# Moving side jobs behind the score pairs in an attention and expert layer

**Trace summary.** How to read it: one execution, slowest core, us unless ns; L and a number is a source line. 1 busy time by engine, 2 the same in 40 slices (tenths; PEclk the granted TensorE clock), 3 DMA queues, 4 the chain that set the end, 5 groups by cost and what they waited for, 6 DMA issues and landing times.

```text
span 1463.1 us, 19932 instructions
## 1 busy us (share of the span) xinstructions
PE 1397.1 (95%) x7882; PEld 710.8 (49%) x7882; DVE 929.7 (64%) x1050; ACT 679.9 (46%) x849; POOL 1186.8 (81%) x534
## 2 busy tenths in 40 slices
PE   5899999999999999999999999999999999987998
PEld 4454545454454545454445454544545454443555
DVE  5666666666666665666666666666666666584544
ACT  5354444444444445444444444544445444453332
POOL 1299899898989898989989898989898999975232
PEclk8799999999999999999999999999999999998999
DMA  7010101010100101010101010000101010000000
GB/s 189 1 44 1 44 1 44 1 44 1 30 15 9 37 1 44 1 44 1 44 1 44 1 43 1 23 23 1 44 1 44 1 44 1 1 0 1 8 8 15
DMA packets 27279, 32.93 MB, mean 23 GB/s; under 512 B 3755, under 2 KB 14643, under 8 KB 27187
## 3 DMA queue, kind: packets, MB, share of 16 engines
q1 hardware_dynamic: 27042, 31.67, 9.1%
q10 hardware_dynamic: 144, 0.00, 0.0%
HBM read 5.31 MB, written 1.05 MB: 4 GB/s over the span
## 4 chain that ended last, share of the span: by engine, by line
PE 76%; DVE 13%; POOL 4%; ACT 4%; issue 3%; DMA 0%; SPq 0%; POOLq 0%; ACTq 0%; DVEq 0%
PE ps L1137 26%; PE ps L1060 13%; DVE peak_parts L870 7%; PE ps L1113 6%; PE ps L1119 6%; PE ps L1116 6%; PE ps L1039 5%; POOL acc L789 4%; PE ps L1042 2%; PE ps L442 2%; PE ps L1161 2%; DVE ps L890 2%; PE ps L424 2%; PE ps L443 2%; PE ps L1150 2%
## 5 line engine op out<-in xcount | busy, mean ns | idle before, releaser
L789 POOL TENSOR_TENSOR acc<-acc,probs 128x1024 f32<-128x1024 f32 x448 | 1065.4, 2378 | 124.1 <-ACT probs L738 68.8
L870 DVE TENSOR_REDUCE peak_parts<-ps 128x2 f32<-128x1024 f32 x512 | 622.6, 1218 | 365.8 <-PE ps L1060 362.1
L738 ACT ACTIVATE probs<-ps 128x1024 f32<-128x1024 f32 x512 | 496.6, 1022 | 455.7 <-PE ps L1119 375.7
L1137 PE MATMUL ps<-probs,v_sb 128*64 128x512 f32 x2048 | 502.0, 606 | 0.0
L1137 PEld LDWEIGHTS ps<-probs,v_sb 128*64 128x64 f32 x2048 | 124.4, 136 | 212.8 <-issue 170.2
L1113 PE MATMUL ps<-q_hi,d_swap_hi 64*128 64x512 f32 x512 | 201.7, 394 | 0.0
L1113 PE MATMUL ps<-q_hi,d_hi 64*128 64x512 f32 x512 | 201.5, 394 | 0.0
L1116 PE MATMUL ps<-q_lo,d_hi 64*128 64x512 f32 x512 | 200.2, 391 | 0.0
L1119 PE MATMUL ps<-q_hi,d_lo 64*128 64x512 f32 x512 | 200.1, 391 | 0.0
L1116 PE MATMUL ps<-q_lo,d_swap_hi 64*128 64x512 f32 x512 | 200.0, 391 | 0.0
L1119 PE MATMUL ps<-q_hi,d_swap_lo 64*128 64x512 f32 x512 | 199.9, 390 | 0.0
(11 more groups left out here) (150 smaller groups left out, 1204.7 us busy)
## 6 DMA issues: line engine op xcount, KB each, us to landing
k_swap_hi<-k_hi SPq DMA_DIRECT2D x64, 128.0 KB, 2.3
d_swap_hi<-d_hi SPq DMA_DIRECT2D x64, 128.0 KB, 2.3
d_swap_lo<-d_lo SPq DMA_DIRECT2D x64, 128.0 KB, 2.3
probs<-in_L_ffn_w_dram SPq DMA_DIRECT2D x2, 512.0 KB, 5.2
shifts<-shift_sb SPq DMA_DIRECT2D x64, 2.0 KB
out_dram<-probs SPq DMA_DIRECT2D x4, 256.0 KB, 2.3
x_in<-in_L_attn_x_dram SPq DMA_DIRECT2D x1, 960.0 KB, 9.3
probs<-in_L_attn_wq_dram SPq DMA_DIRECT2D x1, 512.0 KB, 4.8
```

Of the source, the lines that this page charges most:

```text
L738: act.activation(probs[:, kt % PROBS, :], ps[:, 2 * place:2 * place + 2, :].rearrange("p a b -> p (a b)"), ACT.Exp, scale=SCALE).then_inc( ...
L789: pool.tensor_tensor(total, total if kt > 1 else probs[:, 0, :], probs[:, kt % PROBS, :], ALU.add).then_inc(added, 1)
L870: dve.tensor_reduce(peak_parts[:, :, i // STRETCHES, i % STRETCHES], ps[:, bank:bank + 2, :], AX.X, ALU.max).then_inc(peak_free, 1)
L1137: mm = pe.matmul(ps[at:at + HEAD_DIM, PV_BANK, :], v_sb[:, p, chunk_of(kt) * HEAD_DIM:(chunk_of(kt) + 1) * HEAD_DIM], probs[:, kt % PROBS, ...
```

**Old kernel.**

| what | value |
|---|---|
| median of 3 runs | 1469.3 us (1463.69 to 1469.81) |
| profiled execution, time / span | 1464.93 us / 1463.1 us |
| mean granted TensorE clock | 0.981 of full speed |
| TensorE busy | 1397.1 us, 95% |
| GpSimd busy | 1186.8 us, 81% |
| VectorE busy | 929.7 us, 64% |
| ScalarE busy | 679.9 us, 46% |
| TensorE busy from 640 to 800 us | 157.08 of 160 us, clock 1.00 |
| L870, maximum of a pair, VectorE, x512 | 1218 ns each |
| L890, one part of the reciprocal, VectorE, x128 | 947 ns each |
| L1060 second matmuls (two at once) | 504 ns each |

**Computes.**

```python
h = _layernorm(x) * (1 + ca) + sa                 # x: 2048 x 128
xq, xk, xv = h @ wq.T, h @ wk.T, h @ wv.T         # each reshaped to 16 heads x 2048 x 64
scores = einsum('bhid,bhjd->bhij', xq, xk) * SCALE
scores = softmax(scores, axis=-1)
out = einsum('bhij,bhjd->bhid', scores, xv)       # back to 2048 x 1024
x = x + ga * (out @ wo.T)
h = _layernorm(x) * (1 + cb) + sb
x = x + gb * ffn(h)                               # 8 experts, top 2, and a shared one
```

**Change tried.** Within a place the order of the jobs changes: the sum is put ahead of the pair as before, but q, k, v, out and shift now come behind the pair. "out" moves from place 23 to 27 and the second v from 23 to 27. The reciprocals move to places 6, 7, 9, 11 (even half) and 10, 12, 15, 19 (odd half), the scaling to 13 and 21. ScalarE's copy of the high part of the keys is issued in the place of "step k", one place earlier, and "low k" is at 18 and 22. Waits move with the order: the wait for `mid_ready` goes from the shift to the next counted job, and the first pair of a unit waits on VectorE for the peak to be read.

```diff
 LONG_JOBS = (
-    {3: ("q", 0), 6: ("sum", 0), 15: ("k", 0), 19: ("k", 1), 23: ("out", 0), 25: ("shift", 0)},
-    {3: ("q", 1), 7: ("v", 0), 10: ("sum", 0), 23: ("v", 1), 25: ("shift", 0)},
+    {3: ("q", 0), 15: ("k", 0), 19: ("k", 1), 25: ("shift", 0), 27: ("out", 0)},
+    {3: ("q", 1), 7: ("v", 0), 25: ("shift", 0), 27: ("v", 1)},
 )
+SUM_PLACES = (6, 10)
 
 LOW_PLACES = (
-    {4: ("low q", 0), 16: ("step k", 0), 17: ("low k", 0), 20: ("step k", 1), 21: ("low k", 1)},
+    {4: ("low q", 0), 16: ("step k", 0), 18: ("low k", 0), 20: ("step k", 1), 22: ("low k", 1)},
     {4: ("low q", 1)},
 )
 INVERSES = 4
 SCALE_PLACES = (
-    {7: ("inv", 0), 8: ("inv", 1), 10: ("inv", 2), 11: ("inv", 3), 12: ("scale", 0)},
-    {10: ("inv", 0), 11: ("inv", 1), 14: ("inv", 2), 16: ("inv", 3), 17: ("scale", 0)},
+    {6: ("inv", 0), 7: ("inv", 1), 9: ("inv", 2), 11: ("inv", 3), 13: ("scale", 0)},
+    {10: ("inv", 0), 12: ("inv", 1), 15: ("inv", 2), 19: ("inv", 3), 21: ("scale", 0)},
 )
...
     places = [[] for _ in range(4 * PAIRS)]
-    for place, (kind, i) in LONG_JOBS[half].items():
-        if sums if kind in ("sum", "out") else pairs if kind == "shift" else project:
-            places[place].append((kind, i))
+    if sums:
+        places[SUM_PLACES[half]].append(("sum", 0))
     if pairs:
         for i in range(EARLY_PAIRS, PEAK_PAIRS):
             places[2 * (i - EARLY_PAIRS) + 1].append(("pair", i))
     if early:
         for i in range(EARLY_PAIRS):
             places[2 * (PEAK_PAIRS - EARLY_PAIRS + i) + 1].append(("pair", i))
+
+    for place, (kind, i) in LONG_JOBS[half].items():
+        if sums if kind == "out" else pairs if kind == "shift" else project:
+            places[place].append((kind, i))
...
-                                if kind == "low k":
+                                if kind == "step k":
                                     round_step(Job(jobs_at(t) + (local - 1)), i, 1 - p, head * 2 + (3 + i))
...
                 dve.wait_ge(peak_full, pairs_earlier + 1)
+                if i == 0 and not (isinstance(target_unit, int) and target_unit == 0):
+
+                    dve.wait_ge(peak_ready, target_unit)
...
+            def after_out(heads_done):
+
+                if heads_done is not None:
+                    pe.wait_ge(mid_ready, heads_done)
...
-            def turn_shift(job, target_unit, head_before):
+            def turn_shift(job, target_unit):
 
                 pe.wait_ge(job_free, job.earlier)
-                if head_before is not None:
-
-                    pe.wait_ge(mid_ready, head_before)
                 pe.wait_ge(peak_ready, target_unit + 1)
```

More of the change, by code:

```diff
@@ L1181, in _ @@
                 if kind == "shift":
-                    turn_shift(job, 0, None)
+                    turn_shift(job, 0)
                 jobs += kind in COUNTED
@@ L1196, in body @@
             def body(t):
-                local = 0
+                local, heads_out = 0, None
                 for p, half, head, unit, plan in units(t):
@@ L1209, in body @@
                                 job = Job(jobs_at(t) + local)
+                                if kind in COUNTED:
+                                    after_out(heads_out)
+                                    heads_out = None
                                 if kind in ("q", "k", "v"):
@@ L1220, in body @@
                                     project(head - 1, job)
+                                    heads_out = head
                                 if kind == "shift":
-                                    turn_shift(job, unit + 1, head if half == 0 and not first else None)
+                                    turn_shift(job, unit + 1)
                                 if kind in ("turn", "logits"):
```

**After the run.** Change in run time: -1.7%.

The changed kernel takes 1441.9 us (median of 4, 1441.6 to 1444.8) against 1467.5 us before (median of 4): ratio 0.9829, 95% interval 0.9804 to 0.9854. It is 1.7% faster; the forecast was no change (1467 us, 1452 to 1479).

A forecast was written before the change was run, and what follows sets the result against it. The prediction took TensorE's idle time and the length of its own stream to bound the attention loop. Its terms, -17 + 21 - 3, were summed to about +1 us: no change, 1467 us, range 1452 to 1479.

The forecast's parts named there:

- What bounds the kernel: Attention loop: TensorE sets the time, idle only some 20 us from 160 to 1280 us; GpSimd and VectorE have slack.
- The wait for the shift: TensorE's wait on VectorE for the peak ahead of the shift, 7.3 us, expected to vanish behind the next pair.
- The wait of the pair: TensorE's 5.8 us wait for the score maximum; expected to shrink in part, perhaps a few tenths left at place 13 each head.
- The waits for the keys' low part: TensorE's waits ahead of the outputs' projection (3.4 us) and a key projection (3.4 us), both expected to vanish.
- The price of the new order, +21 us: Scores directly behind a full-float32 job take 0.43 us, not 0.23: 0.20 us for seven jobs in each of 15 heads.
- the other outcome: The dearer order costs nothing and the waits alone give 1450 us; any faster result had chance 0.30.
- my own 3 us for the shift: Added cost: the shift loses one change of kind against its pair, perhaps 0.1 us in each of 31 units.
- -17: Expected gain of about 17 us from TensorE's waits on VectorE, which total 19.9 us.

**Why the prediction was wrong.**

**What bounds the kernel: right.** The forecast was that TensorE sets the time in the attention loop and that only its idle time and the length of its own stream count. From 160 to 1120 us it was busy for 942.5 of 960 us before and for 960.0 after. But part of that stream, too, was time lost to VectorE, as the last step below shows.

**The wait for the shift: right, and slightly small.** I said that this wait, 7.3 us, would vanish behind the next pair, with 0.1 us more in each unit. With the shift alone moved, the kernel took 1457.2 us against 1468.5 on the same chip, and each unit was 0.31 us shorter, 0.25 by the wait and 0.06 by the order.

**The wait of the pair, the cheap product whose maximum VectorE takes: I forecast that a part would stay; all of it went.** I had reckoned that two maxima and two reciprocals, 4.3 us of VectorE, don't fit into 4.1 us of TensorE. In the kernel after, the first reciprocal is done ahead of that stretch (place 6); VectorE then works through maxima and reciprocals in turn and has a pause of 0.36 us behind the scaling, and no pair waits. This part is also worth more than its wait: with the old places of the reciprocals in the otherwise new kernel the time was 1458.1 us against 1441.9, because in the new order VectorE's backlog reaches the pair at place 15 too, which the key projection used to cover. The new order needs the new places. The reverse does not hold: with the projections back ahead of their pairs and the new places kept, the time was 1447.8 us.

**The waits for the keys' low part: right.** I forecast that 3.4 + 3.4 us would vanish, and neither wait is in the trace after. With the earlier copy alone undone, a pause of some 0.12 us for the low part came back ahead of the second key projection, too short to be listed; the even half took 0.19 us more and the kernel 1446.2 us.

**The price of the new order, +21 us: the step that failed.** I charged 0.20 us for each of seven jobs of a head, since scores directly behind a float32 matmul take 0.43 us in place of 0.23. They do: the mean of the scores' first matmuls rose from 394 to 417 ns. What I overlooked is the next pair. In the old kernel a pair behind two score tiles took 0.43 us, and I read that as its price. It was VectorE: two score tiles last 1.4 us and the maximum 1.22 us, so the release came too late for the pair's weights to be loaded while the last score matmuls ran. A job between pair and scores gives VectorE one microsecond more, and the pair takes 0.23. With the maximum over half the columns, every pair behind scores took 0.23 us and the old kernel ran in 1415.8 us, 52.7 us less, where its listed waits of pair and shift come to 13 us. With this slack in place the new order does cost 0.20 us per job, as I had charged, and old and new kernel are level (1415.8 and 1417.0 us). So the charge was right only where VectorE isn't late, and in this kernel it was given back in full: 0.20 us at the scores behind a job, 0.21 at the next pair, net nothing where I had put 21 us. I had named the other outcome, that the dearer order costs nothing, at 1450 us; that left out my own 3 us for the shift, and it lay outside my range.

The sign was in the old trace: a pair behind score tiles that also carry the shift's matmuls, which last 0.46 us longer, took 0.23 us, not 0.43. The chain of the kernel before has both, one step apart:

```profile
646.92 0.43 PE ps L1060 x2
...
651.49 0.23 PE ps L1060 x2
```

and its timeline shows the weight loads (PEld) of the first starting with the matmuls, released by VectorE, and those of the second 0.22 us ahead of them:

```profile
646.86 0.18 PEld L1060 LDWEIGHTS ps<-k_swap_hi,q_hi 64*128 64x128 f32 x2 [0.37 <-DVE peak_parts L870]
646.86 0.49 PE L1060 MATMUL ps<-k_swap_hi,q_hi 64*128 64x512 f32 x2
...
651.10 0.19 PEld L1060 LDWEIGHTS ps<-k_hi,q_hi 64*128 64x128 f32 x2
651.32 0.39 PE L1060 MATMUL ps<-k_hi,q_hi 64*128 64x512 f32 x2
```

The Trainium skill, "TensorE: Matmul & The Clock Gate", section "Step-by-step: what each phase is for", says that TensorE pulls weight loads ahead of matmuls in flight while the matmuls keep their order. The trace agrees: where the release is early the loads start 0.22 us ahead of the pair's matmuls and the pair costs 0.23 us like any scores; where it is late they start together and it costs 0.43.

**The main cause.** TensorE no longer stands idle for VectorE in the loop: 19.9 us of listed waits fell to 0.2 us, and a head is 1.85 us shorter. (Seven pairs of a head are still released late, at 0.43 us.) Per head, 0.62 us come from the shift behind its pair; 0.57 us from the two pauses of pairs that the new places of the reciprocals removed (0.38 and 0.05 us, and 0.07 behind each); and 0.62 us from the two waits for the low part (0.24 us each, and 0.07 behind each). My sum fails by the 21 us that I set against this. Without them it reads -17 - 3 = -20 us, 1447 us; what it lacks is the part of the pair's wait that I had kept (3 us) and the 0.07 us behind each of four pauses in a head, which no list of waits shows (4 us). That makes 27 us, as the loop lost (27.3), and 25.5 of it show in the medians.

**What to carry to other kernels.**

Before charging a change of order for a dearer neighbour, ask of each duration in the chain whether it is a price or a release that came late: look for the same instruction behind a longer predecessor. When an engine serves a bound engine through one buffer, spread its other work so that no two extra pieces fall between two services, and judge the order of the bound engine's jobs together with that; here the order without the spread lost 16 of the 25 us. A release that comes too late for a weight load leaves no gap between matmuls, and here a pause of 0.12 us was in no list of waits, so look at when the weight loads start, and measure the period of the loop.

**What the runs showed of the hardware.**

- A late release costs TensorE about 0.20 us per pair without an idle gap in the matmul rows: the pair of matmuls shows 0.43 us in the chain in place of 0.23, and its weight loads start with the matmuls in place of 0.22 to 0.23 us ahead of them.
- A busy share of 100% left room. The kernel after shows TensorE busy for 960.0 of 960 us from 160 to 1120 us, and the same kernel with a shorter maximum on VectorE still took 25 us less (1417.0 us). The Trainium skill, "Perfetto Trace Analysis", section "Identifying the Most-Contended Engine", warns that the busy time of matmuls is a bad measure of the distance to the limit, since they are pipelined; these runs bear that out.
- Changing from float32 matmuls (projections, weighted sums) to the scores' kind cost 0.20 us at the first pair of matmuls. A job moved in between pair and scores cost 0.20 us where VectorE was early, and nothing where it was late. Whether float32 or the use of all 128 rows makes the price is open.
- A projection behind a pause took 1.16 us in the chain in place of 1.09, and a pair 0.50 in place of 0.43.
